# Modulation columns spread over the early slots of a scan, token weights through DRAM, value words on two engines

## The edit

Layer 0's two gates are now computed in the prologue, into bank 2. Layer 1's shift and scale columns go to slots 1 to 3, layer 0's second shift and scale to slots 4 and 5; the block in slot 17 is gone, and the gates are clamped in slot 15 and spread in slot 16. In slots 2 to 4 the gate product again stands behind the state products. Two of GpSimd's low parts of group weights move from slots 3 and 5 to 5 and 9. In slot 32 VectorE's additions to the rows come later. In layer 0's experts, TensorE broadcasts the token weights of experts 0 to 2 only; the whole table is turned once, written to DRAM and read back to all partitions for experts 3 to 7. The first expert's products begin with the half that ScalarE writes. VectorE takes the keys straight from PSUM, builds half of the value words, and joins the two sums in PSUM.

```diff
+BY_PE = 3
...
+        turned = sS[0:E, BY_PE - 1, :]
+        cd = nc.dram_tensor("cd", (E, S), fp32, kind="Internal").ap()
...
-        GATES = (17, 19)
-        TWO_BANKS = 20
+        SPREAD_AT = 16
+        TWO_BANKS = 18
...
-        WARM = (18, 1, 0, 15, 2, 20, 5, 10, 2, 12)
+        WARM = (18, 5, 0, 15, 2, 20, 2, 10, 2, 12)
...
-        VALUED = (0, 2, 1, 3)
+        VALUED = (0, 2)
+        VALUED_DVE = (1, 3)
...
+            sp.wait_ge(q["cbT_done"], 2)
+            sp.dma_start(cd[BY_PE:E, :], turned[BY_PE:E, :]).then_inc(q["d_csd"], 16)
+            sp.wait_ge(q["d_csd"], 32)
+            sp.dma_start(sS[:, BY_PE:E, :], cd[BY_PE:E, :].partition_broadcast(P)).then_inc(q["d_spread"], 16)
...
+            def gate_columns():
+                pe.wait_ge(q["d_wmg"], 32)
+                pe.wait_ge(q["c_step"], 6)
+                modulation(0, lambda kt: wmg[:, kt, :], range(2), bank[2][:, :], "modb_p")
...
+            def columns_at(s):
+                if s < 4:
+                    second_modulation((s,), bank[6][:, KT * (s - 2):])
+                else:
+                    pe.wait_ge(q["d_wms"], 16)
+                    modulation(0, lambda kt: wms[:, kt, :], (s - 4,), bank[6][:, KT * (s - 2):], "modb_p")
...
                 if s == 1:
                     pe.wait_ge(q["c_step"], 6 * FIRST)
+                    second_modulation((0, 1), bank[5])
...
-                if h0 and s in GATE_FIRST:
-                    gate_product()
+                if s in (2, 3, 4, 5):
+                    if s == 2:
+                        pe.wait_ge(q["c_evac"], 2 * FIRST)
+                    columns_at(s)
...
-            second_modulation()
+            gate_columns()
...
-                if s == GATES[0]:
-                    pe.wait_ge(q["d_wm"], 32)
+                if s == SPREAD_AT:
                     pe.wait_ge(q["c_evac"], 2 * G)
-                    modulation(0, lambda kt: wmr[:, kt, :], range(4), bank[7])
-                if s == GATES[1]:
                     gates_spread(0, bank[7])
...
+                def turned_table():
+                    for t in range(TB):
+                        last = nc.tensor.transpose(bank[4][0:E, t * P:(t + 1) * P], comb[:, t, :], ident)
                     last.then_inc(q["cpT_p"], 1)
...
                 for m in range(nf):
                     for n in (range(m + 2, nf) if m == nf - 4 else range(m + 2, min(m + 3, nf - 2))):
                         products(n)
-                        if n < E:
-                            spread_weights(n)
+                        if n <= BY_PE:
+                            spread_weights(n - 1)
...
-                pe.wait_ge(q["hT_done"], 3 * KT)
                 for kt in range(KT):
+                    pe.wait_ge(q["hT_done"], 2 * KT + kt + 1)
                     last = nc.tensor.matmul(bank[1][:, :], wqk[:, 1, kt, :], hT[:, kt, :],
...
-                if s == H:
-                    for t, at in enumerate([gated(0), gated(1)]):
-                        added(t, at)
...
-                dve.wait_ge(q["a_kc"], 1)
-                nc.vector.tensor_copy(wk[:, 0, 0, ::-1], ks[:]).then_inc(tk[0], 1)
+                dve.wait_ge(q["a_qk"], 1)
+                nc.vector.tensor_copy(wk[:, 0, 0, ::-1], bank[1][:, :]).then_inc(tk[0], 1)
...
+                for x in VALUED_DVE:
+                    value_words(x)
...
-                    link(nc.vector.tensor_copy(sums[:, hs, 0:4], words[:, :, 0:4]))
-                    link(nc.vector.copy_predicated(sums[:, hs, 2:4], qm[:, hs].bitcast(u32).unsqueeze(2)
-                                                   .to_broadcast([P, P // 2, 2]), sums[:, hs, 0:2]))
+                    link(nc.vector.copy_predicated(words[:, :, 2:4], qm[:, hs].bitcast(u32).unsqueeze(2)
+                                                   .to_broadcast([P, P // 2, 2]), words[:, :, 0:2]))
...
-                if s in (1, 3, 5):
-                    low_rows(FIRST + (s + 1) // 2)
+                if s in (1, 5, 9):
+                    low_rows(FIRST + 1 + s // 4)
```

More of the change, by code:

```diff
@@ L162, in build_block @@
         wme = yb[:, 4:8, :].rearrange("p a b -> p (a b)").rearrange("p (k n) -> p k n", k=KT)
-        wmr = wbr[:, 0:G // 2].rearrange("p g n -> p (g n)").rearrange("p (k n) -> p k n", k=KT)
+        wmg, wms = (wB[:, n].rearrange("p h d -> p (h d)").rearrange("p (k n) -> p k n", k=KT) for n in range(2))
         scb = ug[:, 0, 0:KT * P].rearrange("p (k n) -> p k n", n=P)
@@ L345, in _ @@
             sp.dma_start(router[:], io["router"]).then_inc(q["d_rt"], 16)
+            for m in range(2):
+                sp.dma_start(wmg[:, :, m * D:(m + 1) * D], io["wmod"][0, :, :, (2 + 3 * m) * D:(3 + 3 * m) * D])\
+                    .then_inc(q["d_wmg"], 16)
             for kt in range(KT):
@@ L645, in scan_slot @@
                     else:
-                        pe.wait_ge(q["c_evac"], 2 * FIRST)
+                        pe.wait_ge(q["modb_done"], 3)
                     out_product(t, k, bank[6])
@@ L663, in scan_slot @@
                     pe.wait_ge(q["M_done"], n + 1)
-                    if n < TWO_BANKS:
-                        if n:
-                            pe.wait_ge(q["yc_done"], n)
+                    if n == 0:
+                        pe.wait_ge(q["modb_done"], 2)
+                    elif n < TWO_BANKS:
+                        pe.wait_ge(q["yc_done"], n)
                     elif n == TWO_BANKS:
@@ L683, in scan_slot @@
                     last.then_inc(q["ps"], 1)
-                if h0 and s not in GATE_FIRST:
-                    gate_product()
+                if h0:
+                    n, hid = h0
+                    if n:
+                        pe.wait_ge(q["gs_done"], n)
+                    split_product(bank[1][:, :], lambda a, kt: w[a][:, (KT + kt) * P:(KT + kt + 1) * P],
+                                  lambda a, kt: hTs[:, a, kt, :]).then_inc(q["pg"], 1)
                 group_slot(s)
@@ L780, in first_products @@
                     pe.wait_ge(q["fw_done"], 1)
-                    for low, order in enumerate((((0, 1), (0, 0), (1, 1), (1, 0)), ((0, 0), (1, 0), (0, 1), (1, 1)))):
+                    for low, order in enumerate((((0, 0), (1, 0), (0, 1), (1, 1)),) * 2):
                         for n, kt in order:
-                            pe.wait_ge(q["hT_done"], KT + n + 1)
                             if low:
                                 pe.wait_ge(q["hts_done"], KT + kt + 1)
+                            elif kt:
+                                pe.wait_ge(q["hth_done"], KT + 1)
                             else:
-                                pe.wait_ge(q["hth_done"], 2 * KT - kt)
+                                pe.wait_ge(q["act_mixed"], 1)
                             for a in range(2 - low):
@@ L790, in first_products @@
                                                         w13h[0][a][:, f, (n * KT + kt) * P:(n * KT + kt + 1) * P],
-                                                        hTs[:, low, kt, :], start=not low and kt == 1 and a == 0,
+                                                        hTs[:, low, kt, :], start=not low and kt == 0 and a == 0,
                                                         stop=low == 1 and kt == KT - 1)
@@ L823, in mixed_experts @@
                 for ft in range(KT):
-                    turned_rows(1, ft, bank[ft])
-                keep_warm(WARM[4], bank[2][:, :])
+                    turned_rows(1, ft, bank[2 + ft])
+                keep_warm(WARM[4], bank[4][:, :])
                 first_products()
@@ L834, in mixed_experts @@
                 pe.wait_ge(q["cp_done"], 1)
-                for e in range(2):
-                    spread_weights(e)
+                spread_weights(0)
+                turned_table()
                 for m in range(nf):
@@ L1003, in weighted @@
                         else:
-                            pe.wait_ge(q["a_El"], n + 1 - by_pool)
+                            pe.wait_ge(q["a_El"], len(VALUED_DVE) + n + 1 - by_pool)
                     else:
                         pe.wait_ge(q["a_E"], n + 1)
-                        pe.wait_ge(q["a_vwt"], VALUED.index(n // 2) + 1)
+                        if n // 2 in VALUED:
+                            pe.wait_ge(q["a_vwt"], VALUED.index(n // 2) + 1)
+                        else:
+                            pe.wait_ge(q["a_El"], VALUED_DVE.index(n // 2) + 1)
                     for i in range(4):
@@ L1221, in group_slot, with kept_columns, kept_modulation @@
                     keep_meet(gq, bank[7][:, :])
-            def kept_modulation():
+            def kept_columns():
                 act.wait_ge(q["modb_p"], 1)
-                four = bank[2][:, 0:4 * KT].rearrange("p (c d) -> p c d", c=4)
-                for c in range(2):
-                    last = nc.scalar.activation(mods[:, 1, c::2], four[:, c::2, :], ACT.Identity, bias=float(c))
+                nc.scalar.activation(gcol[:, 0], bank[2][:, 0:2 * KT], ACT.Copy).then_inc(q["modb_done"], 1)
```

(108 more changed lines are left out.)

62 lines of the change are left out of this document (26 added, 36 removed).

## What the kernel has to compute

```python
mod = (silu(L0_c) @ L0_wmod).reshape(2, 6, 1, -1)
sa, ca, ga, sb, cb, gb = (mod[:, i] for i in range(6))
ga, gb = (sign(g) * max(abs(g), 0.25) for g in (ga, gb))
h = layernorm(x) * (1 + ca) + sa
x = x + ga * scan_mixer(h)            # 32 heads, 8 groups of keys and queries
h = layernorm(x) * (1 + cb) + sb
x = x + gb * experts0(h)              # 8 routed of width 128 (2 per token) and 1 shared
mod = (silu(L1_c) @ L1_wmod)...       # the same six pieces for layer 1
h = layernorm(x) * (1 + ca) + sa
q, keys, v = h @ Wq.T, h @ Wk.T, h @ Wv.T
# per head: the 32 largest and the 32 smallest keys of the sequence, their values,
# softmax(q * key) over each 32, the sign of q chooses between the two sums
x = x + ga * (out @ Wo.T)
h = layernorm(x) * (1 + cb) + sb
x = x + gb * experts1(h)
```

## The kernel as it stood

| what | value |
|---|---|
| time, median of 3 runs | 433.11 us (433.04 to 433.45) |
| profiled execution, own time | 434.8 us |
| its span (slowest core, core 2) | 432.9 us |
| spans of the 8 cores | 425.4 to 432.9 us |
| busy: TensorE / VectorE / ScalarE / GpSimd | 395.2 / 361.5 / 281.4 / 281.6 us |
| chain of waits, shares | TensorE 65%, VectorE 17%, ScalarE 6%, DMA 4%, GpSimd 3% |

### One profiled run, no edit

The page is one execution under the profiler, slowest core; times in us unless marked ns, Lnnn a source line. Parts: engine busy times, 40 slices in busy tenths (PEclk is TensorE's granted clock), DMA queues, the critical chain, the costliest instruction groups (busy, mean ns, idle before and its releaser), DMA issues.

```text
span 432.9 us, 8517 instructions; the slowest of 8 cores (425.4 to 432.9 us)
## 1 busy us (share of the span) xinstructions
PE 395.2 (91%) x2905; PEld 282.3 (65%) x2905; DVE 361.5 (84%) x761; ACT 281.4 (65%) x652; POOL 281.6 (65%) x298
## 2 busy tenths in 40 slices
PE   8799689799999999999999999997989999958697
PEld 3475556577767767777787767766646665627566
DVE  3598988789999999948999989999757986798845
ACT  1278898889989989837888879892023232585531
POOL 2416465986986986956997798879598734900700
PEclk9699998999999999969999999998989999998779
DMA  7902231313253153232447932500093000020000
GB/s 191 319 19 55 75 96 49 98 51 87 61 97 88 60 177 112 57 97 51 69 128 241 260 120 49 123 2 0 3 287 151 0 0 2 2 55 3 2 2 12
DMA packets 20426, 36.26 MB, mean 84 GB/s; under 512 B 3872, under 2 KB 9760, under 8 KB 19744
## 3 DMA queue, kind: packets, MB, share of 16 engines
q1 hardware_dynamic: 20384, 35.73, 29.3%
HBM read 35.33 MB, written 0.39 MB: 83 GB/s over the span
## 4 chain that ended last, share of the span: by engine, by line
PE 65%; DVE 17%; ACT 6%; DMA 4%; issue 4%; POOL 3%; SPq 0%; DVEq 0%; ACTq 0%; POOLq 0%
PE bank L500 23%; PE bank L590 7%; PE bank L672 5%; PE bank L634 4%; PE bank L681 4%; DMA csb<-csd 3%; PE bank L813 3%; PE bank L624 3%; DVE OH L2085 3%; DVE u L1765 2%; PE bank L426 2%; PE bank L449 2%; DVE ug L1671 1%; DVE wk L2065 1%; DVE m L2057 1%
## 5 line engine op out<-in xcount | busy, mean ns | idle before, releaser
L500 PE MATMUL bank<-hTs,wA 128*128 128x512 bf16 x384 | 93.5, 386 | 3.0 <-DVE u L1765 2.1
L1765 DVE SCALAR_TENSOR_TENSOR u<-bank,chn,u 128x511 f32<-128x511 f32 (+2 forms) x96 | 71.5, 744 | 1.4
L500 PEld LDWEIGHTS bank<-hTs,wA 128*128 128x128 bf16 x384 | 37.9, 100 | 40.7 <-issue 4.3
L2276 POOL TENSOR_TENSOR yb<-yv,gs 128x512 f32<-128x512 f32 x31 | 39.8, 1283 | 23.4 <-DVE yv L1791 17.6
L590 PE MATMUL bank<-wB,yb 128*128 128x256 bf16 x384 | 49.7, 279 | 0.5 <-issue 0.5
L2294 POOL TENSOR_TENSOR yb<-yb 128x512 bf16<-128x512 f32 x31 | 32.6, 1052 | 22.5 <-ACT ysq L1311 16.7
L590 PEld LDWEIGHTS bank<-wB,yb 128*128 128x128 bf16 x384 | 37.7, 99 | 7.2 <-issue 0.7
L1286 ACT ACTIVATE rel<-csb,cs 128x128 f32<-128x128 f32 x128 | 41.3, 415 | 0.0
L672 PE MATMUL bank<-Mm,xbuf 128*128 128x128 f32 x256 | 35.4, 282 | 3.7 <-ACT xbuf L1262 2.8
L672 PEld LDWEIGHTS bank<-Mm,xbuf 128*128 128x128 f32 x256 | 31.9, 194 | 5.6 <-ACT xbuf L1262 3.4
L2282 POOL TENSOR_TENSOR xbuf<-CT,Em 128x384 f32<-128x384 f32 x32 | 34.1, 1067 | 2.1 <-ACT Em L1283 2.1
(11 more groups left out here) (303 smaller groups left out, 943.1 us busy)
## 6 DMA issues: line engine op xcount, KB each, us to landing
wA<-in_win SPq DMA_DIRECT2D x32, 256.0 KB, 5.0
csb<-csd SPq DMA_DIRECT2D x32, 256.0 KB, 4.6
wB<-in_wob SPq DMA_DIRECT2D x8, 512.0 KB, 5.1
w<-in_w SPq DMA_DIRECT2D x2, 1664.0 KB, 13.9
w<-in_w SPq DMA_DIRECT2D x1, 2048.0 KB, 13.1
wbr<-in_wbc SPq DMA_DIRECT2D x1, 1024.0 KB, 12.5
yb<-in_wmod SPq DMA_DIRECT2D x4, 256.0 KB, 8.4
wbr<-in_wmod SPq DMA_DIRECT2D x1, 1024.0 KB, 5.2
```

The source lines that it names most:

```text
L500: last = nc.tensor.matmul(out, wpart(a, kt), hpart(c, kt), start=n == 0, stop=n == 5)
L1765: nc.vector.scalar_tensor_tensor(out=u[:, n % 2, d:S], in0=bank[0][:, 0:S - d], scalar=chn[:, hid, 3 - d:4 - d], in1=u[:, n % 2, d:S], op0 ...
L2276: nc.gpsimd.tensor_tensor(yb[:, n % 8, :], yv[:, n % 2, :], gs[:, n % 4, :], ALU.mult)\
```

## Forecast, written ahead of the run

TensorE was taken to hold the chain from slot 4 through layer 0's experts, other engines for single stretches. Terms summed to about -12.8 us; less 1 us of gain for moving waits, this gave 421.3 us, range 416 to 427.5.

## Measured

The kernel now needs 2.4% less time.

The kernel takes 422.55 us against 433.08 in the same comparison; the ratio is 0.9755, with a 95% interval of 0.9721 to 0.9789. The forecast was 421.3 us. One of the change's four runs took 440.11 us with the cores of one die at a lower granted clock, and the ratio leaves it out.

What follows compares the result with a forecast made beforehand.

Steps and rivals of the forecast that it cites:

- slot 17: Layer 0's slot 17: removing 32 single-column matmuls (4.31 us) and the slow products behind them gains 7 us.
- The prologue's half block: Prologue: TensorE's modulation block of 3.57 us is halved, a gain of 1.8 us.
- The columns in slots 1 to 5: Slots 1 to 5: 48 moved records, about 5.4 us, charged at 3 us since TensorE partly waits there.
- GpSimd's later weight parts: Slots 1 to 5: GpSimd's low parts of group weights come later, a gain of 0.5 us.
- The broadcasts through DRAM: After the scan: five broadcasts of 0.44 us go, one turning is added, on a full TensorE; gain 1.8 us.
- Row additions and first products: After the scan: later row additions and earlier first products of the experts gain 1.5 us.
- keys: The direct key copy and the split wait together gain 1.2 us.
- The value words: Attention: GpSimd's value words hold it for 3.36 us and more; VectorE's share of them gains 2 us.
- The way to a slower time: Five rows read back serially, 23 us, delay expert 3; columns halve the clock: about 435 us; slower given 0.05.
- the 1 us that the forecast took off for waits: Whole kernel: 1 us taken off the summed gain of about 12.8 us, for waits that move on.

## Review

### Why the prediction was right in its time, and wrong in its steps

The forecast of 421.3 us lies 1.3 us from the measured 422.55, and faster was right. The steps missed more than that, to both sides, and that they cancelled is luck. Intervals below are medians of the eight cores; they run between VectorE's output combinations, of which each slot has one.

**The main cause, slot 17.** Taking the 32 single-column matmuls, and the clock that fell behind them, out of slot 17 is the largest single gain: from slot 17's output to slot 19's the time fell from 21.7 to 14.1 us. The prediction put this at 7 us. The rows that it names add up to 5.6 (the block's 4.31 and 1.29 for the slow products behind it), and the rest of the 7 had no row; of what was measured, 6.1 us lie in the interval of the block and 1.4 in the next, from which the gates' clamp left too. That the other engines can close up was right there. Over slots 15 to 20, though, only 3.5 us are left of it (43.88 to 40.41). What the sum lacked is a price for the clamp, four operations on four columns, which the change moves from slot 18 to slot 15, where VectorE holds the chain. With the clamp left out these slots take 36.21 us, so it takes 4.2 us back: 2.6 as VectorE's delay and 1.6 as the clock that fell on six of eight cores while TensorE waited 2.67 us. With the block put back alone, one slot later than before, the stretch is 3.5 us longer; put back in the slot of a clamp that also stands later, only 0.4, since the two cover each other.

**The prologue's half block, 1.8 us.** Not gained: TensorE ends it earlier and waits 2.39 us for VectorE's keys, and from VectorE's first tap (a step of its convolution) to the first tap of slot 0 the time is 24.09 us against 23.74. What the prologue did give was not in the sum: from VectorE's masking of the modulation rows to its first tap 6.57 instead of 8.71 us; the first tap itself starts 1.6 us sooner. With one warm matmul instead of five, five of eight cores fell back to 7.3 to 9.0 us and the median to 7.79, so 1.2 of the 2.1 us are the clock that the five hold up; the rest was not isolated.

**The columns in slots 1 to 5, 3 us charged, and 0.5 gained by GpSimd's later weight parts.** The charge was too high. In slot 1 the 16 records are on the chain of all eight cores (1.68 us), and the time from that slot's first tap to slot 2's output grew by 0.5 us. In slots 2 to 5 TensorE still waits 0.2 to 0.5 us for another engine behind each block of eight, so it had room; slots 2 to 7 became 1.7 us shorter. With the weight parts put back, 0.8 us of that went; the rest is a stage whose clock no longer falls, cause not isolated.

**The broadcasts through DRAM, 1.8 us.** Next to nothing. From the first to the last scaling of an expert's products the kernel before took 26.89 us, the changed one 29.09, and 29.35 with all eight broadcasts on TensorE again. "On a full TensorE" was true before, but in the changed kernel VectorE first waits for layer 1's weights, by 1.8 to 3.9 us. Their load starts after the scan and needs 16 us; it is issued 5.5 us behind the drain's first addition (5.2 before) and lands 21.7 behind it (20.9 before), while the experts start 2.1 us sooner. With VectorE's part on those weights begun two experts later, the stretch was 26.84 us, and 1.1 us of gain was left with what follows it. In that run TensorE's products, at 3.95 us per expert, and VectorE's operations, at 3.9, set the pace almost equally, so TensorE's saving could no longer show in full.

**Row additions and first products, 1.5 us; keys, 1.2 us.** The first gave 0.7 and 2.1 us, more than said; the second 1.4. These are readings of the two traces, not isolated.

**The value words, 2 us.** The stretch gained 3.0 us, of which the sharing is 0.9 (with all four pieces on GpSimd again it took 15.89 instead of 15.00 us). Before the change one core had its full clock at the start of the stretch and took 16.76 us; the rest of the change brings that to 15.89, which fits the joins that lost a copy (2.56 against 3.43 us in that run). The remaining 1.3 of the medians is that fewer cores have a low clock there, two instead of seven.

**The way to a slower time** (five rows at 4.6 us each, expert 3 waiting, columns at half clock) did not come: one transfer of 1280 KB landed in 7.7 us, and the granted clock stayed full on all eight cores in slots 1 to 14.

So the total came out by cancelling. Too little was gained in slots 15 to 20 (3.5 us less than forecast), at the prologue's half block (2.1) and in the experts (4, a forecast of -1.8 and a measured +2.2). Against that stand some 2.5 us of a charge that was not due, 1.2 more in slots 2 to 7, 1.6 from the prologue's start, 2.5 behind the scan and in the attention, and the 1 us that the forecast took off for waits.

### What to carry to other kernels

When work leaves a full engine, look where its small dependent steps go: here four operations on four columns cost 4.2 us in a slot that VectorE holds, more than half of the 6.1 us that the interval of the removed block had gained. Price two suspects one at a time and in different places, since in the same slot they hide each other (0.4 us together, 3.5 us apart). And where a stretch starts sooner, ask which load does not: here a load tied to the end of the scan became the next limit, and it ate the 2.1 us that the experts started sooner.

### What the runs showed of the hardware

- With the clamp two slots later, a VectorE operation on 128x4 elements took 3.33 us beside GpSimd's work and the next one 0.16 us with GpSimd idle; the first ended within 0.02 us of GpSimd's third operation in a row.
- GpSimd's two 128x512 subtractions took 4.89 us beside VectorE's six in the changed kernel, and 2.04 us alone in the run with all value words on GpSimd.
- The same 2.67 us wait of TensorE in the changed kernel left the clock at 1.00 on two cores and brought it to 0.83 over ten us on six; the stretch differs by 1.6 us for it. Without the clamp there is no such wait, and all eight cores stay at 1.00.
- 32 single-column matmuls were followed by six products in 2.6 to 2.7 us on all eight cores in slot 17 of the kernel before. Put back one slot later in the changed kernel, they were followed by six products in 1.46 us on six cores and in 1.7 us on the two others.
